# A macaron block (feed-forward with routed experts, attention, feed-forward): pacing the routed stores and reordering the work between stages

## The diff under test

Router: the first half of the second pass's logits is judged (`judge`, `router`) inside attention's loop. TensorE's `ranks` comes between the two products of the first unit, and `places` of the first half ahead of the other tiles' scaling. W2: the rests of its main part are made in three pieces, two of them in the slot loop. Rows: TensorE adds tiles 2 and 3 in the first pass and 4 and 5 in the second, ahead of the last `unit_out` in the first; `combine` is parted into `gather` and the addition; the weights of keys, queries and values are three transfers between those of the rows. Stores: GpSimd clears 128 columns of `zeros` behind each one and waits for that, and the two waits for all stores so far (`BREAKS`) are gone. TensorE's `keep_warm(8, 6)` comes in both passes.

```diff
 FE, FS = 176, 704
 W2_FIRST = {2: (0, 8), 3: (8, NE)}
-W2_LAST = {7: (0, 4), 8: (4, NE)}
+W2_LAST = {7: (0, 4), 8: (4, 10), 9: (10, NE)}
 PARTED = {3: (0, 2), 4: (2, 5), 5: (5, 8), 6: (8, 11), 7: (11, 14), 8: (14, NE)}
 FM = 112
...
 AHEAD = 8
-BREAKS = (3, 6)
 PAIRED = (0, 1, 6, 7)
-BY_PE = (4, 5)
+BY_PE = ((2, 3), (4, 5))
 NJ = 6
 LAST = FS - (NJ - 1) * P
...
                 for t in range(NT):
                     sp.dma_start(rows[t], of_token[:, t, :]).then_inc(s_row[t], 16)
                     if f == 0 and t == 3:
-                        sp.dma_start(WA[:, :, :], wkqv).then_inc(s_wa, 16)
+                        sp.dma_start(WA[:, :, 0:D], wkqv[:, :, 0:D]).then_inc(s_wk, 16)
+                    if f == 0 and t == 5:
+                        sp.dma_start(WA[:, :, D:2 * D], wkqv[:, :, D:2 * D]).then_inc(s_wq, 16)
+                    if f == 0 and t == 7:
+                        sp.dma_start(WA[:, :, 2 * D:], wkqv[:, :, 2 * D:]).then_inc(s_wa, 16)
                         sp.dma_start(WO[:, :, :], woT).then_inc(s_wa, 16)
                         sp.dma_start(nw[:, :], normw).then_inc(s_wa, 16)
             for t in range(NT):
...
                 pe.wait_ge(s_dg, f + 1)
                 pe.matmul(table_at, ones[:, :], dg[:, :, :].rearrange("p c i -> p (c i)"), start=True, stop=True).then_inc(s_tp4, 1)
-            def unit_in(f, u):
+            def unit_in(f, u, between=None):
                 h, j = u // NJ, u % NJ
                 if u == 0:
                     pe.wait_ge(s_ws, 32)
...
                     mm = pe.matmul(ps[:, 4 + u % 2, :], WS1[:, k, 2 * j, :], XT[:, k, half(h)],
                                    start=k == 0, stop=k == KD - 1)
                 mm.then_inc(s_ug, 1)
+                if between:
+                    between()
                 if not last:
                     for k in range(KD):
                         mm = pe.matmul(ps[:, 6 + u % 2, :], WS1[:, k, 2 * j + 1, :], XT[:, k, half(h)],
...
             def rows_summed(f):
-                pe.wait_ge(s_uh, UNITS * (f + 1))
-                for n, t in enumerate(BY_PE):
+                for n, t in enumerate(BY_PE[f]):
                     pe.wait_ge(s_row[t], 16 * (f + 1))
                     for r in range(TOPK):
-                        mm = pe.matmul(ps[:, 4 + n, 0:D], ident, rows[t][:, r * D:(r + 1) * D],
+                        mm = pe.matmul(ps[:, n, 0:D], ident, rows[t][:, r * D:(r + 1) * D],
                                        start=r == 0, stop=r == TOPK - 1)
                     mm.then_inc(s_xp, 1)
...
                             turned(0, t)
                         if t > 0:
                             logits(0, t - 1)
-                unit_in(f, 0)
-                ranks(f, 0)
+                unit_in(f, 0, lambda: ranks(f, 0))
                 if f == 0:
                     for t in range(HT, NT + 1):
                         if t < NT:
...
                             logits(0, t - 1)
                 unit_in(f, 1)
                 unit_out(f, 0)
+                unit_in(f, 2)
                 ranks(f, 1)
-                unit_in(f, 2)
                 unit_out(f, 1)
+                unit_in(f, 3)
+                unit_out(f, 2)
                 over_partitions(f)
-                for u in range(3, FRONT):
+                for u in range(4, FRONT):
                     unit_in(f, u)
                     unit_out(f, u - 1)
                 unit_out(f, FRONT - 1)
-                if f == 1:
-                    keep_warm(8, 6)
+                keep_warm(8, 6)
                 pe.wait_ge(s_tab, f + 1)
                 slot_turn(f, 0)
...
                 unit_in(f, FRONT)
                 for u in range(FRONT + 1, UNITS):
                     unit_in(f, u)
+                    if f == 0 and u == UNITS - 1:
+                        rows_summed(f)
                     unit_out(f, u - 1)
                 unit_out(f, UNITS - 1)
-                rows_summed(f)
+                if f == 1:
+                    rows_summed(f)
             def attention():
-                pe.wait_ge(s_wa, 48)
                 def project(h, e, cols, bank, done):
                     for k in range(KD):
                         mm = pe.matmul(ps[:, bank + 2 * h + e, :], WA[:, k, cols + e * P:cols + (e + 1) * P], XT[:, k, half(h)],
...
                 for t in range(4):
                     turned(1, t)
+                pe.wait_ge(s_wk, 16)
                 keys_in(0)
                 for t in range(4, 6):
                     turned(1, t)
-                pe.wait_ge(s_xb, adds_to(0, BY_PE[-1]))
+                pe.wait_ge(s_wq, 16)
                 for e in range(NH):
                     query_in(0, e)
                 for t in range(6, 8):
...
                 keys_in(1)
                 for e in range(NH):
                     query_in(1, e)
+                pe.wait_ge(s_wa, 48)
                 for t in range(NT):
                     pe.wait_ge(a_sk, t // 2 + 1)
                     for k in range(KD):
...
             def norm(c):
                 rates(c, 0, 2)
-                for q in range(1, 4):
-                    copied(c, 2 * q - 2)
-                    copied(c, 2 * q - 1)
-                    rates(c, 2 * q, 2)
+                rates(c, 2, 2)
+                for t in range(4):
+                    copied(c, t)
+                rates(c, 4, 2)
+                copied(c, 4)
+                copied(c, 5)
+                rates(c, 6, 2)
                 act.preload_act_table(ACT.Sigmoid)
                 for t in range(NT - 2, NT):
                     copied(c, t)
...
                 for u in range(FRONT):
                     unit(f, u)
                     if f == 0:
+                        if u == 7:
+                            main(u)
                         part(u)
+                if f == 0:
+                    main(8)
+                    main(9)
                 slots(f)
                 for u in range(FRONT, UNITS):
                     unit(f, u)
...
                 decays(3)
                 for i in range(3, NT + 5):
                     step(i)
-                router(1, 0)
+                    if i == NT + 2:
+                        router(1, 0)
             act.preload_act_table_set("natural_log_exp_and_others")
             act.wait_ge(s_set, 1)
...
                 for h in range(2):
                     pool.wait_ge(s_pos, 2 * f + h + 1)
                     for t in range(HT * h, HT * (h + 1)):
-                        if t in BREAKS:
-                            pool.wait_ge(s_disp, 16 * TOPK * (NT * f + t))
                         for r in range(TOPK):
                             pool.indirect_dma_start(
                                 out=slots_dram[:, :], out_offset=bass.IndirectOffsetOnAxis(ap=pos[:, t, r:r + 1], axis=0),
                                 in_=XR[:, t, :], in_offset=None).then_inc(s_disp, 16)
+                            pool.memset(zeros[:, 0:P], 0.0).then_inc(s_pace, 1)
+                            pool.wait_ge(s_pace, TOPK * (NT * f + t) + r + 1)
             def results(f):
                 for i in range(TL):
...
                     ins = dve.tensor_tensor(Hs[u % 2][0:LAST, :], ps[LAST:P, 4 + u % 2, :], Sg[u % 2][0:LAST, :], ALU.mult)
                 ins.then_inc(s_uh, 1)
+            def main(u):
+                dve.wait_ge(s_mh, list(W2_LAST).index(u) + 1)
+                for e in range(*W2_LAST[u], 2):
+                    two = slice(e, e + 2)
+                    ins = dve.tensor_tensor(ML[:, two, :], MR[0:FM, two, :], MH[:, two, :].bitcast(F32), ALU.subtract)
+                ins.then_inc(s_ml, 1)
             def part(f, u):
                 if f == 0 and u in W2_FIRST:
                     dve.wait_ge(s_rh, list(W2_FIRST).index(u) + 1)
...
                         two = slice(e, e + 2)
                         ins = dve.tensor_tensor(RH[FR:P, two, :], MR[FR:P, two, :], RH[FR:P, two, :].bitcast(F32), ALU.subtract)
                     ins.then_inc(s_rl, 1)
-                if f == 0 and u in W2_LAST:
-                    dve.wait_ge(s_mh, list(W2_LAST).index(u) + 1)
-                    for e in range(*W2_LAST[u], 2):
-                        two = slice(e, e + 2)
-                        ins = dve.tensor_tensor(ML[:, two, :], MR[0:FM, two, :], MH[:, two, :].bitcast(F32), ALU.subtract)
-                    ins.then_inc(s_ml, 1)
+                if f == 0 and u == 7:
+                    main(u)
                 for e in range(*PARTED.get(u, (0, 0))):
                     if f == 0:
                         dve.wait_ge(s_wh, e + 1)
...
                 dve.wait_ge(s_tab, f + 1)
                 left(0)
                 e = list(experts_from(0, mybir.EngineType.DVE))
+                shared_sums(f, 1, FRONT)
                 for i in range(TL + 1):
                     if i + 1 < TL:
                         if len(e) == i + 1:
                             e.extend(experts_from(i + 1, mybir.EngineType.DVE))
                         left(i + 1)
```

(67 more changed lines are left out.)

## What the kernel has to compute

```python
x = x + 0.5 * ffn(layernorm(x))
x = x + attention(layernorm(x))
x = x + 0.5 * ffn(layernorm(x))

def ffn(x):        # 16 experts of 176 columns, 4 for each token, and a shared one of 704
    shared = silu_and_mul(x @ shared_gate_up_w.T) @ shared_down_w.T
    shared = shared * sigmoid(x @ sgate_w.T)
    topk_w, topk_ids = top_k(softmax(x @ gate_w.T), 4)
    for e in range(16):
        coef = sum(where(topk_ids == e, topk_w, 0))
        acc += (silu_and_mul(x @ w13[e].T) @ w2[e].T) * coef[:, None]
    return shared + acc

def attention(x):  # two heads of 128, gated linear attention in chunks of 64
    q, f, v = silu(x @ Wq.T), sigmoid(x @ Wk.T), x @ Wv.T
    o = chunked_gla(q, v, log_sigmoid(f))
    return rmsnorm(o, norm_w) @ Wo.T
```

## The kernel as it stood

| | value |
|---|---|
| time, median of 3 runs | 449.88 us |
| time of the profiled execution | 450.42 us |
| its span | 448.6 us |
| TensorE (PE) busy | 401.3 us (89%) |
| VectorE (DVE) busy | 301.2 us (67%) |
| ScalarE (ACT) busy | 201.9 us (45%) |
| GpSimd (POOL) busy | 190.1 us (42%) |
| chain that ended last: TensorE, GpSimd, DMA, VectorE | 59%, 14%, 9%, 7% |
| chain, the dispatch's stores on GpSimd and their landing | 14.2% and 5.0% |
| mean granted TensorE clock, share of full speed | 0.966 |

### One profiled run, no edit

The page is one execution under the profiler, slowest core; times in us unless marked ns, Lnnn a source line. Parts: engine busy times, 40 slices in busy tenths (PEclk is TensorE's granted clock), DMA queues, the critical chain, the costliest instruction groups (busy, mean ns, idle before and its releaser), DMA issues.

```text
span 448.6 us, 8747 instructions
## 1 busy us (share of the span) xinstructions
PE 401.3 (89%) x2239; PEld 322.8 (72%) x2239; DVE 301.2 (67%) x943; ACT 201.9 (45%) x564; POOL 190.1 (42%) x199
## 2 busy tenths in 40 slices
PE   5978993499999999987996989699989999999996
PEld 3644552399999999563475974366569999999954
DVE  5567968177777777287398657637757777777637
ACT  2225543166666666323755653011136666666610
POOL 0074847134454544322045411767605454444532
PEclk8699999599999999998999999989999999999999
DMA  7999961344544442390000009822244444445167
GB/s 243 342 266 385 347 165 46 112 117 137 150 131 149 137 140 87 130 396 2 0 0 0 3 1 329 311 100 93 91 120 130 148 135 142 140 137 148 63 242 263
DMA packets 41023, 68.17 MB, mean 152 GB/s; under 512 B 5072, under 2 KB 32208, under 8 KB 40976
## 3 DMA queue, kind: packets, MB, share of 16 engines
q1 hardware_dynamic: 33392, 45.84, 33.3%
q0 software_dynamic: 7584, 21.77, 13.8%
HBM read 42.42 MB, written 25.17 MB: 151 GB/s over the span
## 4 chain that ended last, share of the span: by engine, by line
PE 59%; POOL 14%; DMA 9%; issue 7%; DVE 7%; ACT 2%; SPq 1%; DVEq 0%; POOLq 0%
POOL slots L907 14%; PE ps L486 7%; PE ps L490 7%; PE ps L487 7%; DMA slots<-XR,pos 5%; PE ps L471 5%; PE ps L579 4%; PE ps L519 3%; PE ps L514 2%; PE ps L518 2%; PE ps L516 2%; PE ps L497 2%; PE ps L515 2%; PE ps L498 2%; PE ps L426 2%
## 5 line engine op out<-in xcount | busy, mean ns | idle before, releaser
L914 POOL DMA_INDIRECT rows<-ar,idx x94 | 90.2, 959 | 117.9 <-ACT ar L762 117.3
L907 POOL DMA_INDIRECT slots<-XR,pos x64 | 71.1, 1111 | 71.1 <-DVE pos L1084 36.4
L486 PE MATMUL ps<-WH,xt 128*128 x188 | 69.2, 369 | 0.0
L487 PE MATMUL ps<-WL,xt 128*128 x188 | 61.1, 327 | 0.0
L1143 DVE TENSOR_TENSOR xl<-ps,xt 128x256 fp32r<-128x256 f32 x94 | 39.9, 424 | 25.5 <-ACT xt L751 11.8
L1127 DVE SCALAR_TENSOR_TENSOR ar<-ps,XR,ar 128x112 f32<-128x112 f32 x94 | 31.4, 334 | 37.9 <-ACT ar L756 37.8
L449 PE MATMUL ps<-WS,ar 128*128 128x256 f32 (+1 forms) x192 | 47.6, 393 | 9.3 <-DVE ar L996 8.5
L449 PEld LDWEIGHTS ps<-WS,ar 128*128 128x128 f32 (+1 forms) x192 | 36.6, 194 | 26.1 <-issue 13.6
L756 ACT ACTIVATE ar<-ps 128x176 f32<-128x176 f32 x94 | 29.9, 318 | 51.6 <-PE ps L490 51.6
L471 PE MATMUL ps<-cst,XR 128*128 128x128 f32 x188 | 36.9, 278 | 15.6 <-issue 14.8
L426 PE MATMUL ps<-XT,WS 128*128 128x512 f32 x96 | 47.6, 620 | 1.8 <-ACT sgt L739 1.0
(11 more groups left out here) (171 smaller groups left out, 841.8 us busy)
## 6 DMA issues: line engine op xcount, KB each, us to landing
XR<-slots SPq DMA_DIRECT2D x94, 144.0 KB, 2.2
WR<-w SPq DMA_DIRECT2D x8, 1408.0 KB, 17.6
WR<-rows SPq DMA_DIRECT2D x16, 512.0 KB, 6.9
slots<-zeros SPq DMA_DIRECT2D x1, 2304.0 KB, 12.9
MR<-w2r SPq DMA_DIRECT2D x2, 1024.0 KB, 19.6
MR<-w2m SPq DMA_DIRECT2D x1, 1792.0 KB, 16.7
rows<-ar,idx POOLq DMA_INDIRECT x94, 2.4
X<-x SPq DMA_DIRECT2D x4, 256.0 KB, 4.6
```

The costliest lines, as they stand in the source:

```text
L486: pe.matmul(to, token, WH[:, bass.ds(e, 1), k, :].rearrange("p a n -> p (a n)"), start=k == 0, stop=False)
L487: pe.matmul(to, token, WL[:, bass.ds(e, 1), k, :].rearrange("p a n -> p (a n)"), start=False, stop=False)
L907: pool.indirect_dma_start(out=slots_dram[:, :], out_offset=bass.IndirectOffsetOnAxis(ap=pos[:, t, r:r + 1], axis=0), in_=XR[:, t, :], in_o ...
L914: pool.indirect_dma_start(out=rows_dram[:, :], out_offset=bass.IndirectOffsetOnAxis(ap=idx[:, i:i + 1], axis=0), in_=ys[i % NY], in_offset ...
```

## On the chip

The edit cost 1.2% of the run time.

The changed kernel took 455.66 us, the median of 24 runs (452.01 to 460.58), beside 451.42 us for the kernel before on the same chips (24 runs, 445.86 to 455.30). The ratio is 1.0125, with a 95% interval of 1.0093 to 1.0158: it is slower by some 5.6 us. Its profiled execution took 455.35 us, with a span of 453.5 us. A few disturbed runs are in the medians and not in the ratio.

The account below looks back on a forecast made before the run. GpSimd's stores or the returning rows were taken to set the pace, not arithmetic. First dispatch -6, before attention -3.5, second dispatch +1.5 and tail -0.5 sum to -8.5 us: 441.5 us, range 434 to 450.

Parts of the forecast that it names:

- A clear costs 0.25 us with its wait, 7.8 us a dispatch: Both dispatches: clearing 128 columns behind each store, with its wait, costs 0.25 us, or 7.8 us for 31.
- Spaced stores lose most of the stalls, as the queue drains between them: First dispatch: stores spaced by clears lose most of some 9.5 us of single-store stalls.
- The second dispatch with the earlier judging loses 1.5 us: Second dispatch: breaks return 3.8 us, clears cost about 7.8, earlier judging returns 2 to 3; a loss of 1.5 us.
- The first dispatch returns 6 us: First dispatch: breaks gone, fewer stalls and ranks about 1.5 us earlier outweigh the clears; 6 us gained.
- Split weights and TensorE's rows return 3.5 us between feed-forward and attention: Between feed-forward and attention: split weights and TensorE taking tiles 2, 3 shorten the wait for rows; 3.5 us gained.
- The tail gains 0.5 us: Tail of the second pass: left at a gain of 0.5 us.
- The case that the forecast named for the slower side: Clears of 0.6 us, stalls stay: dispatches grow some 8 and 13 us, about 465 us; slower by over 1%: 0.10.

## Looking back

### Why the prediction was wrong

The forecast was a gain of 8.5 us, 441.5 us in a range of 434 to 450; the kernel became 1.25% slower, 455.66 us. The main cause of the measured outcome is the clear behind each store in the second dispatch: it lengthened that dispatch, for which all other engines then waited, from 46.21 to 51.46 us. With breaks instead of clears there, and all else of the change kept, the kernel took 451.26 us, a ratio of 1.001 to the kernel before; with neither, 447.12 us (0.992); and the clears without breaks in the kernel before, and nothing else, took 454.46 us (1.011).

Point by point, the steps of the forecast:

- *A clear costs 0.25 us with its wait, 7.8 us a dispatch.* Right in kind and a little high: undisturbed stores now start every 1.46 us and not every 1.265, 0.20 us more, 6.2 us a dispatch.
- *Spaced stores lose most of the stalls, as the queue drains between them.* This step failed, and in its mechanism. In the first dispatch what was neither free stores (31 undisturbed intervals of 1.265 us, 39.2), breaks (9.1) nor clears (6.2) went from 9.4 to 8.2 us; in the second, where no such gain was counted, it grew from 2.6 to 6.0 us. With neither clears nor breaks the second dispatch took 43.44 us, only 4.2 above the free stores, so there was little for spacing to cure; the first took 51.81 us, and 51.84 to 57.20 us in the six profiled kernels with clears there. Most of the stalls are long stores, which no clear relieves: all 95 stores over 1.15 us, of 512 in eight profiles, overlap VectorE's subtractions of weight rests, and no store that overlaps none takes over 1.12 us. Over the usual 0.96 us they cost the first dispatch 7.2 and 7.3 us without clears and 4.3 to 9.7 with them. That these subtractions hold the stores up is read from the traces and not tested.
- *The second dispatch with the earlier judging loses 1.5 us.* This step failed, by its size. The dispatch lost 5.25 us where 4.0 were counted (clears +6.2, breaks -4.4, pauses and longer stores +3.4). The breaks were worth 4.4 us and not the 3.8 of the forecast, which took the landing of a store for the distance to the next. The first store came only 0.7 us earlier after attention's last tile (9.66 instead of 10.35 us), not 2 to 3; of five further kernels that put back other parts and keep the earlier judging it was 8.6 us in four, so 1.7 at best, and 11.0 in the fifth. A cost that was not in the sum came on top: TensorE, done 8.8 us earlier, waited 11.80 us and returned at 1.2 GHz, with transposes of 0.66 us instead of 0.41, and 1.42 us more were lost by the last result store. This last part hangs little on the clears: in six further kernels that undo parts of the change or bring the clears alone, the same stage took 104.0 to 105.0 us, beside 104.4 with the whole change and 103.0 before, with TensorE waiting from 4.1 to 11.8 us ahead of it.
- *The first dispatch returns 6 us.* Its last store did start 5.4 us earlier (73.98 instead of 79.37 us). That this is near the forecast is luck in part: the breaks gave 9.1 us and not 8.5, the clears took 6.2 and not 7.8, and the stalls gave 1.2 us, where the 6 us need 3.8 (8.5 of breaks and 1.5 of earlier ranks, less 7.8 of clears, leave 2.2; and 3.8 is less than half of the 9.5 us that should have gone for the most part). Only 3.1 us were left at the last result store. VectorE's shared sums and rests, 5.4 us that had been done while it waited, now stand between the first tiles: from the last store to the last result store the four profiled kernels with this work there took 107.5 to 108.9 us, the four with it ahead of the slots 104.3 to 105.2. Putting it back did not shorten the kernel, however: 456.61 us (1.009) in the whole change, and 448.27 us (0.9916) beside 447.12 (0.9917) without clears in the second dispatch. The first dispatch took longer then, 56.24 and 57.20 us, with a store of 5.45 us in the one and two of 3.32 and 3.62 us in the other beside VectorE's subtractions.
- *Split weights and TensorE's rows return 3.5 us between feed-forward and attention.* This was too much: in the profiles it was 1.7 us, from the last result store to the first projection (20.0 instead of 21.7), and 0.7 to 1.3 in the five further kernels that keep this part. The wait for rows did shrink, from 8.14 to 3.85 us, but the chain of waits now runs there through VectorE's additions and normalization, which the forecast had not counted.
- *The tail gains 0.5 us.* It lost 2.0: from the last result store to VectorE's end 20.8 us passed, not 18.8. All six profiled kernels with the change's tail show 20.3 to 20.8, and the two with the old one, that of the kernel with clears alone among them, 18.8 and 18.9. In the six the slowest of the eight transfers of rows landed 11.5 to 12.0 us after its issue, instead of 10.1 and 10.2. Why the same bytes take longer stays open.

So both halves of the sum missed: the loss was put at 1.5 us where it was near 6 (5.25 in the second dispatch and 1.42 behind it, less the 0.69 won ahead of it), and the gains of 10 us that were to outweigh it came to nothing measurable, as the ratio of 1.001 without the second dispatch's clears shows. The case that the forecast named for the slower side, a clear of 0.6 us, is not what happened: a clear of 0.20 us was enough.

### What to carry to other kernels

When one engine alone sets when a stage can begin, anything put between its instructions is paid once for each of them: price it by instructions times interval, in every place where the helper is used, and not only in the pass that it was meant for. Two uses of one loop can be limited differently; here the first dispatch, beside weight loading and VectorE's subtractions, took as long without clears (51.8 us) as in the shortest profile with them (51.8), and the second, with few stalls to lose, 8.0 us less. And before spacing instructions against a stall, look in the trace for what runs beside each long one: here it was another engine's work, which spacing does not move. And count what an earlier finish of another engine buys: TensorE was done 8.8 us sooner, waited for the same stores, and came back at half the clock.

### What the runs showed of the hardware

- A pause of 2.1 to 2.3 us of GpSimd after the 28th indirect store, which no wait of the program explains, stands in the second dispatch of the kernel before (2.33 us), of the changed one (2.11) and of that with neither clears nor breaks there (2.33 us, between 310.57 and 313.91), whatever is between the stores; in the first dispatch without clears and breaks it was 5.27 us. Its cause stays open.
- An indirect store of GpSimd takes 0.96 us for the most part, and up to 5.45 us beside VectorE's subtractions of two operands in SBUF; none that overlaps no such subtraction takes more than 1.12 us. In the changed kernel the store from 67.24 us takes 3.00 us beside six subtractions from 66.70 to 69.40 us.
- VectorE's addition of 256 columns takes 0.39 to 0.42 us alone in the changed kernel and 1.37 to 1.53 us where GpSimd was already adding. In the kernel with breaks for clears in its second dispatch one that began at 198.06 us, 0.02 us ahead of GpSimd's, took 0.42 us. GpSimd's and VectorE's timelines at the end of the changed kernel:

```profile
447.40 2.48 POOL L966 TENSOR_TENSOR WR<-WR 128x512 f32<-128x512 f32 x2 [7.82 <-DMA WR<-rows]
```

```profile
448.69 1.47 DVE L1190 TENSOR_TENSOR WR<-WR 128x256 f32<-128x256 f32 x1 [0.70 <-POOL WR L966]
...
450.54 0.42 DVE L1190 TENSOR_TENSOR WR<-WR 128x256 f32<-128x256 f32 x1
```

The Trainium skill says in the "GPSIMD Engine Reference", Specifications, that GpSimd's interfaces to SBUF are shared with VectorE, with contention where a VectorE instruction has two inputs in SBUF. The trace agrees: 1.47 us at 448.69, beside GpSimd's two additions from 447.40 to 449.88, and 0.42 us at 450.54, after them.
